# Three GpSimd operations split by halves, and unread TensorE products of 128 columns

## What was changed

The three GpSimd operations run as two of 256 columns each, and the semaphore is raised by the second. The unread products read and write 128 columns instead of 512, and their counts go from 9, 4 and 11 to 24, 8 and 24.

```diff
--- before.py
+++ after.py
@@ -325,7 +325,9 @@
 
             def do_mXlo(n):
                 pool.wait_ge(S["mXhi"], n)
-                pool.tensor_tensor(xT["m"][1][:], x0T[:], as_f32(xT["m"][0][:]), ALU.subtract).then_inc(S["mXlo"], 1)
+                for c in range(C):
+                    last = pool.tensor_tensor(xT["m"][1][:, c], x0T[:, c], as_f32(xT["m"][0][:, c]), ALU.subtract)
+                last.then_inc(S["mXlo"], 1)
 
             def do_mAlo(n):
                 pool.wait_ge(S["mAhi"], n)
@@ -337,7 +339,9 @@
                 pool.tensor_tensor(rstd["m"][:], ve["m"][:], minus_half[:], ALU.pow).then_inc(S["mR"], 1)
 
             def do_x1b(n):
-                pool.tensor_tensor(x1b[:], x1[:], bv_bc[:].unsqueeze(1).broadcast_to([128, G, D]), ALU.add).then_inc(S["x1b"], 1)
+                for g in range(G):
+                    last = pool.tensor_tensor(x1b[:, g], x1[:, g], bv_bc[:], ALU.add)
+                last.then_inc(S["x1b"], 1)
 
             def do_aP(n):
                 pool.wait_ge(S["aEx"], n)
@@ -356,7 +360,9 @@
 
             def do_x2b(n):
                 before("hH1", n)
-                pool.tensor_tensor(x2b[:], x2[:], bout_bc[:].unsqueeze(1).broadcast_to([128, G, D]), ALU.add).then_inc(S["x2b"], 1)
+                for g in range(G):
+                    last = pool.tensor_tensor(x2b[:, g], x2[:, g], bout_bc[:], ALU.add)
+                last.then_inc(S["x2b"], 1)
 
             def do_gM(n):
                 pool.wait_ge(S["Lmask"], 32 * n)
@@ -473,7 +479,7 @@
             def warm(name, count):
 
                 for _ in range(count):
-                    pe.matmul(bank_of(name)[:], Wm[0][:, 0, 0:128], Wm[0][:, 0], start=True, stop=True)
+                    pe.matmul(bank_of(name)[:, 0:128], Wm[0][:, 0, 0:128], Wm[0][:, 0, 0:128], start=True, stop=True)
 
             def transposes(name, src):
 
@@ -710,7 +716,7 @@
             pe.wait_ge(S["weights_lo"], WEIGHT["loP"]); do_aG(1, edge=True); pe.wait_ge(S["mL1"], 2); pe.wait_ge(S["mAlo"], 2)
             do_mA1(2); do_mA0(2, edge=True); pe.wait_ge(S["weights_lo"], WEIGHT["loV"]); pe.wait_ge(S["aXf"], 1); do_aV(1)
             pe.wait_ge(S["aGT"], 1); do_aS(1); pe.wait_ge(S["mH1"], 2); pe.wait_ge(S["mXlo"], 3); do_mW0(3); do_mW1(3, edge=True)
-            pe.wait_ge(S["aEx"], 1); warm("aPV1", 9); pe.wait_ge(S["aVlo"], 1); pe.wait_ge(S["aPlo"], 1); do_aPV1(1)
+            pe.wait_ge(S["aEx"], 1); warm("aPV1", 24); pe.wait_ge(S["aVlo"], 1); pe.wait_ge(S["aPlo"], 1); do_aPV1(1)
             do_aPV0(1, edge=True); pe.wait_ge(S["edge_dve"], EDGE["mN", 2]); do_aXT(2); do_mA0(3); pe.wait_ge(S["mL1"], 3)
             do_mA1(3); do_aG(2, edge=True); pe.wait_ge(S["aXf"], 2); do_aV(2); pe.wait_ge(S["mH1"], 3); pe.wait_ge(S["mXlo"], 4)
             do_mW0(4); do_x2T(1); do_mW1(4, edge=True); pe.wait_ge(S["hXlo"], 1); do_aS(2)
@@ -786,10 +792,10 @@
             pe.wait_ge(S["edge_act"], EDGE["ek0", 32]); do_S1(32); do_S0(32); pe.wait_ge(S["eT01"], 31); do_T11(31); do_ksj(30)
             do_PV0(31); do_PV1(31); pe.wait_ge(S["kylo1"], 30); do_y010(30); pe.wait_ge(S["x01"], 32); do_y011(30); do_out1(31)
             do_kT(30); do_out0(31); do_Ty1(30); do_Ty0(30); do_v1(32); do_TT1(30); do_TT0(30); do_v0(32, edge=True); do_T00(32)
-            pe.wait_ge(S["ev1"], 32); do_T10(32); pe.wait_ge(S["kH1"], 30); warm("kXT", 4); do_kXT(31); pe.wait_ge(S["eT10"], 32)
+            pe.wait_ge(S["ev1"], 32); do_T10(32); pe.wait_ge(S["kH1"], 30); warm("kXT", 8); do_kXT(31); pe.wait_ge(S["eT10"], 32)
             pe.wait_ge(S["edge_dve"], EDGE["M01", 32]); do_T01(32, edge=True); pe.wait_ge(S["kXlo"], 31); do_y21(31); do_y20(31)
             pe.wait_ge(S["eT01"], 32); do_T11(32); do_PV0(32); do_PV1(32); do_ksj(31); do_y011(31); do_out1(32); do_out0(32)
-            do_kT(31); do_y010(31); do_Ty1(31); do_Ty0(31); do_TT1(31); do_TT0(31); pe.wait_ge(S["kH1"], 31); warm("kXT", 11)
+            do_kT(31); do_y010(31); do_Ty1(31); do_Ty0(31); do_TT1(31); do_TT0(31); pe.wait_ge(S["kH1"], 31); warm("kXT", 24)
             do_kXT(32); do_y20(32); do_y21(32); do_ksj(32); do_y011(32); do_kT(32); do_y010(32); do_Ty1(32); do_Ty0(32)
             do_TT1(32); do_TT0(32)
```

## The program it belongs to

```python
x = _layernorm(x + L0(x, adj))        # mean of the neighbours, linear, relu
x = _layernorm(x + L1(x, adj))        # attention with weights adj * exp(q.k)
x = _layernorm(x + L2(x, adj))        # 8 heads, softmax + adj + exp(-adj), output product
x = _layernorm(x + L3(x, adj))        # three hops by a normalized transition matrix, relu
return x
```

## The kernel as it stood

| what | value |
|---|---|
| median of 3 runs | 1112.26 us (1111.48 to 1112.88) |
| profiled execution, its own time | 1111.95 us |
| its span | 1110.2 us |
| TensorE busy | 1078.9 us (97%) |
| VectorE busy | 945.5 us (85%) |
| ScalarE busy | 763.9 us (69%) |
| GpSimd busy | 469.0 us (42%), 755 instructions |
| chain that ended last, share of TensorE | 92% |

### Its profile

One profiled execution on the slowest core, in us unless ns is written; L12 is line 12 of the kernel. 1 busy time (PEld: TensorE's weight loads), 2 busy tenths in 40 slices (PEclk: granted clock), 3 DMA queues, 4 the chain that ended last, 5 costly groups with the idle time before them and its releaser, 6 DMA issues.

```text
span 1110.2 us, 27466 instructions
## 1 busy us (share of the span) xinstructions
PE 1078.9 (97%) x8832; PEld 997.1 (90%) x8832; DVE 945.5 (85%) x3791; ACT 763.9 (69%) x2383; POOL 469.0 (42%) x755
## 2 busy tenths in 40 slices
PE   6899999999999999999999999999999999999994
PEld 5799999999999999999999999999999999999983
DVE  4789988988888988888988888988888888988874
ACT  4567777766767767767777677777677677677672
POOL 4654344445443345444344434344533444343311
PEclk9899999999999999999999999999999999999999
DMA  6210121111111111111111111111111110100001
GB/s 231 88 46 27 40 59 38 48 48 34 34 43 34 48 48 34 34 43 34 48 48 34 34 43 34 48 48 34 37 40 35 47 48 0 37 26 27 15 16 34
DMA packets 53685, 48.59 MB, mean 44 GB/s; under 512 B 13328, under 2 KB 49040, under 8 KB 53648
## 3 DMA queue, kind: packets, MB, share of 16 engines
q1 hardware_dynamic: 53648, 48.14, 14.3%
HBM read 39.73 MB, written 8.39 MB: 43 GB/s over the span
## 4 chain that ended last, share of the span: by engine, by line
PE 92%; DVE 3%; DMA 2%; ACT 1%; SPq 1%; issue 1%; POOL 0%; ACTq 0%; DVEq 0%; POOLq 0%
PE bank L428 23%; PE bank L430 22%; PE bank L429 22%; PE bank L515 6%; PE bank L531 5%; PE bank L522 5%; PE bank L483 4%; PE bank L592 2%; PE bank L697 1%; DMA bout_bc<-in_L_gnn_b_out 1%; PE bank L703 1%; DMA x<-in_x 1%; SPq L180 1%; PE bank L476 0%; DMA x0T<-in_x_T 0%
## 5 line engine op out<-in xcount | busy, mean ns | idle before, releaser
L803 ACT ACTIVATE work<-bank 128x512 f32<-128x512 f32 x256 | 149.7, 600 | 68.9 <-PE bank L522 46.1
L428 PE MATMUL bank<-xT_h_hi,Wqkv_hi 128*128 128x256 f32 x512 | 146.8, 287 | 0.0
L429 PE MATMUL bank<-xT_h_lo,Wqkv_hi 128*128 128x256 f32 x512 | 144.2, 282 | 0.0
L430 PE MATMUL bank<-xT_h_hi,Wqkv_lo 128*128 128x256 f32 x512 | 143.8, 281 | 0.0
L359 POOL TENSOR_TENSOR x2b<-x,bout_bc 128x512 f32<-128x512 f32 x32 | 41.6, 1300 | 222.6 <-DVE h_h L1305 222.5
L429 PEld LDWEIGHTS bank<-xT_h_lo,Wqkv_hi 128*128 128x128 f32 x512 | 96.5, 188 | 0.0
L428 PEld LDWEIGHTS bank<-xT_h_hi,Wqkv_hi 128*128 128x128 f32 x512 | 96.5, 188 | 0.0
L430 PEld LDWEIGHTS bank<-xT_h_hi,Wqkv_lo 128*128 128x128 f32 x512 | 96.3, 188 | 0.0
L428 PE MATMUL bank<-Wy_hi,xT_k_hi 128*128 128x258 f32 (+1 forms) x256 | 92.2, 360 | 2.4 <-DVE xT_k_lo L1326 1.4
L429 PE MATMUL bank<-Wy_lo,xT_k_hi 128*128 128x258 f32 (+1 forms) x256 | 87.0, 340 | 0.0
L430 PE MATMUL bank<-Wy_hi,xT_k_lo 128*128 128x258 f32 (+1 forms) x256 | 87.0, 340 | 0.0
(11 more groups left out here) (215 smaller groups left out, 3974.5 us busy)
## 6 DMA issues: line engine op xcount, KB each, us to landing
x0T<-in_x_T SPq DMA_DIRECT2D x32, 256.0 KB, 2.6
x<-in_x SPq DMA_DIRECT2D x32, 256.0 KB, 2.7
adj<-in_adj_rows SPq DMA_DIRECT2D x64, 128.0 KB, 2.1
out<-y SPq DMA_DIRECT2D x32, 256.0 KB, 2.3
adj0T<-in_adj_T SPq DMA_DIRECT2D x32, 128.0 KB, 2.0
adj1T<-in_adj_T SPq DMA_DIRECT2D x32, 128.0 KB, 2.0
work<-in_L_gnn_W_qkv SPq DMA_DIRECT2D x1, 1536.0 KB, 9.0
mrow<-in_nodemask SPq DMA_DIRECT2D x32, 32.0 KB, 2.5
```

What stands on the lines that cost most here:

```text
L428: pe.matmul(o, lhs[0], rhs[0], start=first, stop=False, skip_group_check=skip)
L429: pe.matmul(o, lhs[0], rhs[1], start=False, stop=False, skip_group_check=skip)
L430: return pe.matmul(o, lhs[1], rhs[0], start=False, stop=last, skip_group_check=skip)
L803: return act.activation(dst, src, ACT.Copy)
```

## On the chip

The kernel needs nearly the same time, 0.18% more.

The changed kernel took 1114.70 us as the median of 22 runs (1111.58 to 1119.12), beside 1112.55 us for the kernel before in 22 runs (1111.24 to 1114.55). The ratio is 1.0018, with a 95% interval of 1.0011 to 1.0026: slower by a fifth of a per cent, and 1 lies outside the interval. The spread has more than doubled. The profiled execution took 1112.7 us, so it is one of the quicker ones, with a span of 1110.9 us.

A forecast was written before the change was run, and what follows sets the result against it. TensorE was taken to bound the kernel, busy 898.49 of 900 us between 100 and 1000 us. GpSimd's added work was put off the path and possible clock gains and losses left at zero: 1112.2 us, between 1109.8 and 1115.4.

The forecast's parts named there:

- the last gap: TensorE's gap before the end: 24 short products take 2.6 us, eleven long 2.8; VectorE's normalization sets its end, nothing moves.
- the first gap: TensorE's gap near the start: 24 short products take 2.6 us where nine long took 2.3; a held clock returns some 2 us.
- The clock, left at zero: Granted clock around TensorE's gaps: some 2 us gained at the start or as much lost at another gap; sum left at zero.
- the risk: If 128-column products count for less to the clock, a gap other than the one at the start could lose some 2 us.
- GpSimd's halves: Three split GpSimd operations for each of 32 pairs: 0.22 us more each, some 22 us of GpSimd time, none on the path.
- the other two gaps: Start: 24 short products, 2.6 us for 2.3, perhaps 2 us back by clock; near 1068 us: 8, 0.9 us for 1.0.
- The rival that was named: Two passes per 128-column product, 216 ns: overruns the last gap by 2.4 us, the first by about 1; slower had 0.23.

## Review

### Why the prediction was wrong

The forecast was no change: 1112.2 us, with all terms summing to zero. The kernel became slower by 0.18% (0.11 to 0.26), to 1114.70 us, inside the range of 1109.8 to 1115.4 us. That the range held it was in part luck, since its upper end had been set by another mechanism (below).

**The main cause.** The 24 unread products of 128 columns in the last gap do not do for TensorE's clock what eleven of 512 did. In 19 of 22 executions the mean granted clock is 0.992 or less, against none of 49 before. In the one of them that was profiled the products behind the gap run at 1.2 in place of 2.4 GHz, with a clock of 0.50 from 1087.5 to 1097.8 us, and the end from the start of the fill on took 25.8 us in place of 24.1 us. With only these products changed the kernel took 1114.88 us against 1112.33 us (ratio 1.0025, 1.0008 to 1.0042). With the whole change, but 24 products of 256 columns there, it took 1112.38 us against 1112.42 us (1.0003), and none of 11 executions had such a mean clock. With the gap left empty it took 1113.78 us (1.0013), so the short products were no better than none.

**The step that failed: the last gap, put at nothing.** The prediction looked at the length of the fill. It said that 24 short products take as long as eleven long ones, that VectorE's normalization sets the end of the gap, and that "nothing moves there". The length was about right. Nine of 512 columns took 2.20 us and not 2.3, and at the full clock 24 of 128 took 2.79 us in the first gap and 2.89 us in the last, 116 to 120 ns each, against 108 ns forecast from transposes, and in an execution that kept its clock the end took 24.1 us with them, as with the eleven long ones. But nobody reads what the fill makes, so beside its length only its effect on the clock could count, and for this gap that effect was given no price. Alone it cost 2.55 us in the medians.

**The clock, left at zero.** The prediction named the risk, that another gap could lose as much as the first may gain, and set one against the other, some 2 us each way. The two were not alike. The first gap gained nothing: with it alone changed the kernel took 1112.51 us (ratio 1.0003). The stretch at half speed at 41 us, on which the hope rested, was a matter of that execution: four other profiles with the nine long products have the clock at 1.00 there. It had not even cost the 2 us, since near 95 us that execution was no later, counted from the gap, than the others with whole operations on GpSimd (60.40 us against 60.41 to 60.48 us). One profile had been read as if it were the kernel.

**GpSimd's halves.** They were forecast to cost GpSimd some 22 us and the kernel nothing. The cost to GpSimd was about right: 16.7 us more busy time (485.7 against 469.0). Between 100 and 1000 us none of it is on the path, as was said: TensorE was busy for 899.01 of 900 us. But the halves are not neutral. Alone they gave 1111.19 us against 1112.33 us (0.9987, 0.9978 to 0.9996). Of these 1.1 us the profiles show 0.9 in TensorE's waits for two normalizations of VectorE, near 35 and 124 us. The first took 1.56 us in place of 2.09 us, beside half an operation of GpSimd and not a whole one; the second took 0.81 us in place of 1.84 us, with GpSimd's operation coming later beside it. So the change is a loss of about 0.25% in the last gap and a gain of about 0.13% from the halves, and the other two gaps add 0.03% and 0.05%, neither of which can be told from nothing. That sums to 0.20%, beside 0.18% measured.

**The rival that was named.** A product of 128 columns that takes two passes, 216 ns, was given as the way to 1115.5 us. At the full clock it took 116 to 120 ns. The time came near that number by another way.

The Trainium skill, page "TensorE: Matmul & The Clock Gate", section "What's actually happening", says that the low clock is the default and that activity takes it away. The empty gap agrees, with 9 of 11 executions at a mean of 0.992 or less. The same section says that what the gate goes by is not reset when a kernel starts, so that where the clock moves differs between runs. The traces agree: the kernel before lost it at 41 us in one execution, and four other kernels, unchanged up to there, lost it between 20 and 32 us instead, with a mean of 0.76 to 0.89 over that stretch.

What stays open: nine executions at a mean clock of 0.987 or 0.988, with a median of 1116.58 us, make much of the loss, and no profile fell on one of them. By the mean (0.991 in the profiled execution) they have an estimated 8 us more at half speed, and where these lie was not seen. What the profiles do show does not add up to the medians: with 24 products of 256 columns, and with GpSimd's halves and eleven of 512, the clock fell as well, for 3.4 us inside the fill, and the end took 25.6 and 25.4 us, little less than the 25.8 us of the changed kernel. That long products come out better over many executions is shown by the times and the mean clocks; how much of it is fewer falls and how much is shorter ones is not.

### What to carry to other kernels

Work that only fills a gap has to be judged by the clock behind it, over many executions, and not by whether it fits the gap: here 24 products of 128 columns filled 2.9 us and did no better than an empty gap, while with 24 of 256 or eleven of 512 the clock was up behind them in all five profiles. The mean granted clock of each run is a cheap witness, since it parts the kernels here (19 of 22 against 0 of 49) better than their times do, but it is blind to short falls: two profiles with 3.4 us at half speed inside the fill have a mean of 0.995, like the kernel before. Before a stretch at half speed is counted as something to win, see in a second execution that it comes back.

### What was not expected of the hardware

A run of 24 unread products with 128 columns each, with TensorE shown as busy for 3.00 of 3.00 us, saw the granted clock fall to a mean of 0.76 and then to 0.50: here a full busy row did not mean that the clock stayed. Long products did not always keep it either. In the profile of GpSimd's halves alone the clock fell during the eleven products of 512 columns and was back behind them (chain, then stretches):

```profile
1084.51 4.37 PE bank L482 x11
1088.89 0.45 PE bank L489 x4
```

```profile
1086.00:1089.00 3.00, 3.00 (x11) 2.33 (x11) 1.02 (x5) 0.00 (x0) 1.44 (x4) 0.63 0.00 0
1089.00:1092.50 3.50, 2.04 (x15) 1.59 (x13) 1.01 (x2) 1.33 (x3) 0.00 (x0) 1.00 0.00 0
```

The fill took 4.37 us in place of 2.79 us, and the real products ran at 1.00. The slow stretch fell on products that nobody reads, and it was not free: it held the transposes back, and the end from the start of the fill on took 25.4 us, 1.3 us more than where the clock stayed up.

And splitting made GpSimd slower and the kernel quicker: operations that took 1286 to 1300 ns in one piece took about 1490 to 1610 ns in two, and with the split alone the kernel became quicker by 0.13%. At one step VectorE's operation then came first (0.81 in place of 1.84 us), at another it had a half beside it and not the whole (1.56 in place of 2.09 us).
